# Projecting the second pair of value heads earlier and two key heads later in a fused attention and feed-forward kernel

## The chip, the cores and the metric

One Trainium2 chip, all 8 NeuronCores. The metric is device time in microseconds (us) of the slowest core, as the median of several executions.

## What is computed

One post-norm transformer block in fp32: x is 2 x 1024 x 512. Attention has 32 query heads and 8 key/value heads of 128 dims, rotary positions and a causal sliding window of 128 keys; then x = layernorm(x + attention(x)), and x = layernorm(x + ffn(x)), where the feed-forward part is a SiLU-gated pair of 512 x 1376 matrices with low-rank additions of rank 16.

```
q, k, v = x @ wq, x @ wk, x @ wv          # 32, 8 and 8 heads of 128
q, k = rope(q), rope(k)
scores = q k^T / sqrt(128), -max outside (j <= i and j > i - 128)
x = layernorm(x + softmax(scores) v @ wo)
x = layernorm(x + lora(silu(lora(x, w1)) * lora(x, w3), w2))
```

## The kernel before

Each core owns 256 tokens and sees the 128 before them. Cores 0 and 4 have nothing before them, for which a table "outside" rules those keys out. Every fp32 product is made of three matmuls of a split form (hi*hi, hi*lo, lo*hi): ScalarE writes the rounded half (w_hi, L738), VectorE the rest (w_lo, L963). Both halves of a weight chunk are made on the core. SyncE loads the chunks in the order of the list CHUNKS into five raw slots, and a slot is loaded again when the w_lo of its last chunk is done (L395).

The attention goes in 16 units u: key/value head g = u // 2 with its four query heads, and block b = u % 2 of 128 queries. The lists KEYS_AT, VALUES_AT and OUTS_AT say in which unit which projection is made; fills_of(u) turns them into "fills": a key head ("k", g) is 12 matmuls of 384 columns, two query heads ("q", n) are 24 of 256, a pair of value heads ("v", j, part) is 24 of 256 (12 for its short part). Ahead of the units come seven fills of the lead (u = -1), of which the last is key head 1. From the fourth fill on, two PSUM banks ps_proj take turns, so a fill waits until the fill two before it has been read (wait_bank).

TensorE's order is written out by hand. In unit u: turn_probs(u-1), the four transposes of the unit before into ps_pt (L532); score(u) (L522); the fills that are no values; output projections (ps_outs, L423 to L425); value fills; values(u-1), the product with the masked probabilities (ps_o). For the softmax of unit u, VectorE's row_max merges two key ranges (L1024), in a unit with b = 0 also applies "outside" (L1030), and takes the maximum (L1034); ScalarE's exponentials(u) follow (L773); VectorE's normalise(u) makes the reciprocals (L1039) and multiplies probs (L1041); turn_probs(u) in the next unit needs this. GpSimd rotates queries and keys (by_sin L905, rotate L921; ScalarE swaps the halves before at L758/L759 and VectorE makes by_cos at L1007/L1009) and makes the masked copies for values(u) (mask, L931), from pt_hi of ScalarE and pt_lo of VectorE. Each engine runs its list in order: a step that waits holds all behind it.

VectorE's order before: the lead drains each fill and splits a chunk behind most; then per unit: split_pt(u-1), split_o(u-2), row_max(u), drain of the key fill, first split, normalise(u), drain of the first other fill, second split, and so on. ScalarE: split_pt(u-1), split_o(u-2), first split, drain of the key fill, exponentials(u), then other drains and splits. GpSimd: mask(u-1), then by_sin and rotate of each fill. splits_by_period() deals the chunks out: 6 in the lead, 2 in each of units 0 to 2, then up to 3.

The lists that order this are these:

```
KEYS_AT = [-1, -1, 0, 1, 5, 7, 10, 13]
VALUES_AT = [(-1, -1), (2, 4), (8, 9), (12, 13)]
OUTS_AT = [3, 4, 5, 6, 7, 9, 10, 11, 12, 13, 14, 14, 15]
SPLIT_LIMITS = {-1: 6, 0: 2, 1: 2, 2: 2, UNITS - 1: 1}
```

## Time and profile before

| what | value |
|---|---|
| median of 3 runs | 247.7 us (247.38 to 247.75) |
| the profiled execution, its own time | 247.62 us |
| its span on the slowest core (core 7) | 245.9 us (the cores: 243.8 to 245.9 us) |
| busy: PE, DVE, ACT, POOL | 95%, 78%, 62%, 51% |
| HBM read | 34.5 MB, 142 GB/s over the span |

PE is TensorE, DVE is VectorE, ACT is ScalarE, POOL is GpSimd and SP is SyncE. All times within the span are in us from its start. A row of a timeline gives start, length, engine, line, operation, tiles and shapes; in brackets stands how long the engine idled ahead of it and on whom it waited. The ends of matmuls are modelled, so lengths of matmul work are better read from start to start.

### The profile page before, as it was taken

What the parts mean: (1) busy time and instruction counts of PE and PEld (TensorE: products, weight loads), DVE (VectorE), ACT (ScalarE), POOL (GpSimd) and SP (SyncE); (2) the same over time, 40 slices, a digit from 0 to 9 for tenths busy, and PEclk for the clock granted to TensorE, in tenths of its full rate; (3) what the DMA queues carried; (4) which work ended last, traced back from release to release, by engine and by line L of the source; (5) the groups of instructions that cost most, each with busy time, mean ns of one, the idle gap of its engine ahead of it and who ended that gap; (6) DMA issues with size and microseconds to landing.
All of it is one profiled execution on the core that took longest, in us unless ns stands there. A gap on an engine that the chain in (4) does not pass through costs nothing.

```text
span 245.9 us, 4353 instructions; the slowest of 8 cores (243.8 to 245.9 us)
## 1 busy us (share of the span) xinstructions
PE 233.6 (95%) x1558; PEld 210.9 (86%) x1558; DVE 191.4 (78%) x287; ACT 153.0 (62%) x330; POOL 126.3 (51%) x120
## 2 busy tenths in 40 slices
PE   7999969989999999999999999997999999999991
PEld 2989868988998989989989999886778999999981
DVE  2477997988989989979899887847587367777744
ACT  3486588488488396576874946617834365576542
POOL 0049999988679959948798659443300000000000
PEclk9999999999999999999999999999999999999998
DMA  5996744134445625553435510098971227970002
GB/s 158 296 294 190 191 151 141 75 111 148 129 139 157 196 67 172 167 174 131 109 99 175 153 66 4 32 248 246 234 278 43 88 65 209 251 260 13 0 0 85
DMA packets 12117, 35.30 MB, mean 144 GB/s; under 512 B 1472, under 2 KB 1856, under 8 KB 12096
## 3 DMA queue, kind: packets, MB, share of 16 engines
q1 hardware_dynamic: 11952, 34.90, 47.2%
q8 instruction: 12, 0.20, 0.3%
q10 hardware_dynamic: 144, 0.13, 0.2%
q14 instruction: 9, 0.07, 0.1%
HBM read 34.50 MB, written 0.52 MB: 142 GB/s over the span
## 4 chain that ended last, share of the span: by engine, by line
PE 64%; issue 5%; POOL 3%; DMA 3%; DVE 3%; ACT 2%; POOLq 0%; SPq 0%; ACTq 0%
PE ps_proj L425 9%; PE ps_proj L423 9%; PE ps_proj L424 9%; PE ps_outs L425 5%; PE ps_outs L423 5%; PE ps_outs L424 5%; PE ps_scores L522 5%; DMA w_raw<-weights 3%; PE ps_pt L532 3%; POOL masked L931 2%; PE ps_o L423 2%; PE ps_o L425 2%; PE ps_o L424 2%; PE ps_scores L423 2%; PE ps_scores L425 2%
## 5 line engine op out<-in xcount | busy, mean ns | idle before, releaser
L963 DVE TENSOR_TENSOR w_lo<-w_raw,w_hi 128x1024 fp32r<-128x1024 f32 (+1 forms) x54 | 77.3, 1440 | 9.6 <-ACT w_hi L738 9.4
L738 ACT ACTIVATE w_hi<-w_raw 128x1024 fp32r<-128x1024 f32 (+2 forms) x59 | 54.5, 947 | 7.6 <-DMA w_raw<-weights 7.2
L905 POOL TENSOR_TENSOR swapped<-swapped,cos_sin 128x512 f32<-128x512 f32 (+1 forms) x24 | 32.1, 1338 | 35.5 <-ACT swapped L759 35.5
L773 ACT ACTIVATE probs<-ps_scores,neg_max 128x128 f32<-128x128 f32 x64 | 22.6, 366 | 28.1 <-DVE neg_max L1034 28.1
L423 PE MATMUL ps_proj<-x_hi,w_hi 128*128 128x256 f32 (+1 forms) x128 | 38.7, 303 | 0.4 <-DVE w_lo L963 0.4
L425 PE MATMUL ps_proj<-x_hi,w_lo 128*128 128x256 f32 (+1 forms) x128 | 37.1, 290 | 0.0
L424 PE MATMUL ps_proj<-x_lo,w_hi 128*128 128x256 f32 (+1 forms) x128 | 37.1, 290 | 0.0
L931 POOL TENSOR_SCALAR_AFFINE_SELECT masked<-pt_hi 128x512 fp32r<-128x512 f32 x32 | 26.1, 839 | 13.6 <-ACT pt_hi L780 13.5
L921 POOL TENSOR_TENSOR q_rot<-by_cos,swapped 128x512 f32<-128x512 f32 x16 | 32.0, 1998 | 2.2
L423 PE MATMUL ps_outs<-w_hi,o_hi 128*128 128x512 f32 x64 | 25.8, 403 | 0.0
L425 PE MATMUL ps_outs<-w_hi,o_lo 128*128 128x512 f32 x64 | 25.4, 396 | 0.0
L424 PE MATMUL ps_outs<-w_lo,o_hi 128*128 128x512 f32 x64 | 25.3, 396 | 0.0
L423 PEld LDWEIGHTS ps_proj<-x_hi,w_hi 128*128 128x128 f32 x128 | 24.0, 188 | 0.8 <-DVE w_lo L963 0.8
L931 POOL TENSOR_SCALAR_AFFINE_SELECT masked<-pt_lo 128x512 fp32r<-128x512 f32 x32 | 24.2, 777 | 0.0
L424 PEld LDWEIGHTS ps_proj<-x_lo,w_hi 128*128 128x128 f32 x128 | 24.1, 188 | 0.0
L425 PEld LDWEIGHTS ps_proj<-x_hi,w_lo 128*128 128x128 f32 x128 | 24.0, 188 | 0.0
L522 PE MATMUL ps_scores<-k_rot,q_rot 128*128 128x160 f32 x128 | 20.1, 300 | 0.0
L758 ACT ACTIVATE swapped<-ps_proj 64x512 f32<-64x512 f32 (+1 forms) x23 | 12.9, 563 | 9.0 <-PE ps_proj L425 6.5
L522 PEld LDWEIGHTS ps_scores<-k_rot,q_rot 128*128 128x128 f32 x128 | 17.9, 190 | 0.1
L1041 DVE TENSOR_TENSOR probs<-probs,inv_sums 128x512 f32<-128x512 f32 x16 | 14.7, 919 | 0.5
L425 PEld LDWEIGHTS ps_outs<-w_hi,o_lo 128*128 128x128 f32 x64 | 12.0, 188 | 2.9
L423 PEld LDWEIGHTS ps_outs<-w_hi,o_hi 128*128 128x128 f32 x64 | 12.0, 188 | 2.7 <-DVE o_lo L963 0.4
(180 smaller groups left out, 600.7 us busy)
## 6 DMA issues: line engine op xcount, KB each, us to landing
w_raw<-weights SPq DMA_DIRECT2D x43, 512.0 KB, 4.0
w_raw<-weights SPq DMA_DIRECT2D x12, 256.0 KB, 4.5
w_raw_late<-weights SPq DMA_DIRECT2D x7, 320.0 KB, 4.0
x_raw<-x_cols SPq DMA_DIRECT2D x4, 384.0 KB, 6.0
w_raw_late<-weights SPq DMA_DIRECT2D x3, 512.0 KB, 4.5
w_raw<-weights SPq DMA_DIRECT2D x4, 320.0 KB, 5.1
w_raw_late<-weights SPq DMA_DIRECT2D x3, 256.0 KB, 3.5
rows<-x_rows SPq DMA_DIRECT2D x1, 512.0 KB, 4.9
```

The lines of the kernel that those rows point to most:

```text
L423: pe.matmul(out_, a[0], b[0], start=start, stop=False, skip_group_check=goes_on)
L424: pe.matmul(out_, a[0], b[1], start=False, stop=False, skip_group_check=goes_on)
L425: return pe.matmul(out_, a[1], b[0], start=False, stop=stop, skip_group_check=goes_on)
L522: mm = pe.matmul(scores[:, a, at * KEYS:(at + 1) * KEYS], q, k_rot[:, g, first_key:first_key + KEYS], start=True, stop=True)
L738: act.activation(w_hi[:, split_slot(chunk), 0:wide], raw(chunk, slice(0, P), slice(0, wide)), ACT.Copy).then_inc(w_hi_done, 1)
L758: act.activation(swapped[0:half, r % 2, 0:wide], ps[half:HEAD, 0:wide], ACT.Copy)
L773: e = act.activation(place, merged_row, ACT.Exp, bias=neg_max[:, s:s + 1], accum_out=sums[:, s:s + 1])
L905: pool.tensor_tensor(part, part, table, ALU.mult).then_inc(by_sin_done, 1)
L921: pool.tensor_tensor(place, *parts, ALU.add).then_inc(rotated, 1)
L931: pool.affine_select(out=masked[:, part + before, :].rearrange("p (h q) -> p h q", h=GROUP), in_=src[:, :, :], compare_op=ALU.is_ge, fill= ...
L963: dve.tensor_tensor(out_, full, hi, ALU.subtract).then_inc(done, 1)
L1041: dve.tensor_tensor(probs[:, :, :], probs[:, :, :], inv_sums[:, :].unsqueeze(2).broadcast_to([P, SUBS, P]), ALU.mult).then_inc(probs_done, 1)
```

## The change

The second pair of value heads is projected in units 0 and 1 in place of 2 and 4, key head 2 in unit 2 in place of 0 and key head 3 in unit 4 in place of 1. Fills up to unit 1 use the form of the lead, in which the two products with w_hi come first and only the third waits for w_lo. On VectorE, row_max(0) now stands in the lead ahead of the drain of key head 1 and of the last split; in units 0 and 1 normalise (on ScalarE exponentials) comes ahead of key drains, though no key fill is left in these two units. On GpSimd mask(0) stands between by_sin and rotate of the query fill of unit 0. "outside" becomes a table of floats that is added (0 or the lowest float) in place of a predicated copy, and the four reciprocals of a unit are kept in unused columns of the scores' PSUM bank in place of SBUF. From the splits of unit 3 on, the chunk order is the one of before: the chunks of the lead become q0, q1, q2, k1, q3, v1 (before: q0, q1, q2, k1, k2, q3), of unit 0 q4, k2 (k3, q4), of unit 1 q5, q6 (q5, v1), of unit 2 wo0, k3 (q6, wo0).

```diff
--- before.py
+++ after.py
@@ -57,8 +57,8 @@
 Q_FILLS = Q_HEADS // 2
 V_CHUNKS = KV_HEADS // 2
 LEAD = 3
-KEYS_AT = [-1, -1, 0, 1, 5, 7, 10, 13]
-VALUES_AT = [(-1, -1), (2, 4), (8, 9), (12, 13)]
+KEYS_AT = [-1, -1, 2, 4, 5, 7, 10, 13]
+VALUES_AT = [(-1, -1), (0, 1), (8, 9), (12, 13)]
 OUTS_AT = [3, 4, 5, 6, 7, 9, 10, 11, 12, 13, 14, 14, 15]
 OUT_PARTS = Q_HEADS // 2
 PAIRED = 4
@@ -113,6 +113,7 @@
 
 
 FILLS = [f for u in range(-1, UNITS) for f in fills_of(u)]
+LOW_LAST = sum(len(fills_of(u)) for u in range(-1, 2))
 FILL_NO = {f: n for n, f in enumerate(FILLS)}
 ROPE_NO = {f: n for n, f in enumerate([f for f in FILLS if f[0] != "v"])}
 V_NO = {f: n for n, f in enumerate([f for f in FILLS if f[0] == "v"])}
@@ -207,9 +208,8 @@
         w_hi = sb(ctx, "w_hi", [P, SPLIT_SLOTS, WIDE], f32r)
         w_lo = sb(ctx, "w_lo", [P, SPLIT_SLOTS, WIDE], f32r)
         id_sb = sb(ctx, "id_sb", [P, P])
-        outside_sb = sb(ctx, "outside_sb", [P, SUBS, P], i32)
+        outside_sb = sb(ctx, "outside_sb", [P, SUBS, P])
         merging_sb = sb(ctx, "merging_sb", [P, PAIR, SUB], i32)
-        none_before = sb(ctx, "none_before", [P, P])
         cos_sin = sb(ctx, "cos_sin", [P, 2, SEEN])
 
 
@@ -284,6 +283,8 @@
                        [(ps_out[1][:, 0:HALF], slice(0, HALF)), (ps_scores[:, BANK:BANK + HALF], slice(HALF, DIM))]]
         halves = [to for to, _ in down_places[1]]
         ps_turn, ps_low, ps_g, ps_low2 = ps_o, ps_pt, ps_pt, ps_o
+
+        inv_sums = ps_scores[:, PAIR * KEYS:PAIR * KEYS + SUBS]
         scores = ps_scores[:, :].rearrange("p (a c) -> p a c", a=SUBS // PAIR)
         pt_by_head = ps_pt[:, :].rearrange("p (s h q) -> p h s q", s=SUBS, h=GROUP)
 
@@ -481,7 +482,7 @@
 
                 kind, f, chunk = fill[0], FILL_NO[fill], fill[:2]
                 ps = fill_bank(f)
-                if f < len(fills_of(-1)):
+                if f < LOW_LAST:
                     pe.wait_ge(w_hi_done, CHUNK_NO[chunk] + 1)
                 else:
                     pe.wait_ge(w_split, plain_no(chunk) + 1)
@@ -496,17 +497,19 @@
                     sums = [(slice(h * width, (h + 1) * width),
                              [(w(chunk, slice((h * KD + k) * HEAD, (h * KD + k + 1) * HEAD)), x(k, tokens)) for k in range(KD)])
                             for h in range(2 if kind == "q" else 1)]
-                for cols, operands in sums:
-                    if f >= len(fills_of(-1)):
+                if f >= LOW_LAST:
+                    for cols, operands in sums:
                         for k, (a, b) in enumerate(operands):
                             mm = three(ps[:, cols], a, b, k == 0, k == KD - 1)
-                        continue
+                else:
 
                     for n, (a_part, b_part) in enumerate(((0, 0), (0, 1), (1, 0)) if kind != "v" else ((0, 0), (1, 0), (0, 1))):
                         if n == 2:
                             pe.wait_ge(w_split, plain_no(chunk) + 1)
-                        for k, (a, b) in enumerate(operands):
-                            mm = pe.matmul(ps[:, cols], a[a_part], b[b_part], start=(n, k) == (0, 0), stop=(n, k) == (2, KD - 1))
+                        for h, (cols, operands) in enumerate(sums):
+                            for k, (a, b) in enumerate(operands):
+                                mm = pe.matmul(ps[:, cols], a[a_part], b[b_part], start=(n, h, k) == (0, 0, 0),
+                                               stop=(n, h, k) == (2, len(sums) - 1, KD - 1))
                 mm.then_inc(fill_done, 1)
 
             def score(u):
@@ -845,9 +848,12 @@
                 for chunk in places[0]:
                     split_w(chunk)
                 keys, others = drains_of(u)
+                if u < 2:
+                    exponentials(u)
                 for fill in keys:
                     drain(fill)
-                exponentials(u)
+                if u >= 2:
+                    exponentials(u)
                 for fill in others[:1]:
                     drain(fill)
                 for chunk in places[1]:
@@ -946,11 +952,13 @@
                     by_sin(fill)
                     rotate(fill)
             for u in range(UNITS):
-                if u:
+                if u >= 2:
                     mask(u - 1)
                 for fill in fills_of(u):
                     if fill[0] != "v":
                         by_sin(fill)
+                        if fill == [f for f in fills_of(0) if f[0] != "v"][-1]:
+                            mask(0)
                         rotate(fill)
             mask(UNITS - 1)
             for call in range(BLOCKS):
@@ -1026,19 +1034,17 @@
                 dve.wait_ge(row_merged, u + 1)
                 if b == 0:
 
-                    dve.wait_ge(const_set, 3)
-                    dve.copy_predicated(all_rows, outside_sb[:, :, :].rearrange("p (a b) c -> p a b c", b=PAIR),
-                                        none_before[:, :].unsqueeze(1).unsqueeze(1).broadcast_to([P, SUBS // PAIR, PAIR, P])
-                                        ).then_inc(halo_masked, 1)
+                    dve.tensor_tensor(all_rows, all_rows, outside_sb[:, :, :].rearrange("p (a b) c -> p a b c", b=PAIR), ALU.add)\
+                        .then_inc(halo_masked, 1)
                     dve.wait_ge(halo_masked, u // BLOCKS + 1)
                 dve.tensor_reduce(neg_max[:, :].rearrange("p (a b) -> p a b", b=PAIR), all_rows, AX.X, ALU.max,
                                   negate=True).then_inc(max_done, 1)
 
             def normalise(u):
                 dve.wait_ge(exp_done, u + 1)
-                dve.reciprocal(inv_sums[:, :], sums[:, :]).then_inc(inv_done, 1)
+                dve.reciprocal(inv_sums, sums[:, :]).then_inc(inv_done, 1)
                 dve.wait_ge(inv_done, u + 1)
-                dve.tensor_tensor(probs[:, :, :], probs[:, :, :], inv_sums[:, :].unsqueeze(2).broadcast_to([P, SUBS, P]),
+                dve.tensor_tensor(probs[:, :, :], probs[:, :, :], inv_sums.unsqueeze(2).broadcast_to([P, SUBS, P]),
                                   ALU.mult).then_inc(probs_done, 1)
 
             def split_pt(u):
@@ -1131,28 +1137,39 @@
                     low(g_lo[:, i % G_SLOTS, :], gate[:, i % 2, :], g_hi[:, i % G_SLOTS, :].bitcast(f32), g_split)
 
             dve.memset(ones[:, :], 1.0).then_inc(ones_set, 1)
-            dve.memset(none_before[:, :], NEG).then_inc(const_set, 1)
             for k in range(KD):
                 split_x(k)
             split_w(SPLITS[-1][0])
             dve.wait_ge(rope_loaded, 16)
             for n, fill in enumerate(fills_of(-1)):
+                if n == len(fills_of(-1)) - 1:
+                    row_max(0)
                 drain(fill)
                 for chunk in splits_after(n):
                     split_w(chunk)
             for u in range(UNITS):
                 places = split_places(u)
-                if u:
+                keys, others = drains_of(u)
+                if u == 0:
+                    normalise(0)
+                    for fill in keys:
+                        drain(fill)
+                    for chunk in places[0]:
+                        split_w(chunk)
+                else:
                     split_pt(u - 1)
-                if u >= 2:
-                    split_o(u - 2)
-                row_max(u)
-                keys, others = drains_of(u)
-                for fill in keys:
-                    drain(fill)
-                for chunk in places[0]:
-                    split_w(chunk)
-                normalise(u)
+                    if u >= 2:
+                        split_o(u - 2)
+                    row_max(u)
+                    if u >= 2:
+                        for fill in keys:
+                            drain(fill)
+                    for chunk in places[0]:
+                        split_w(chunk)
+                    normalise(u)
+                    if u < 2:
+                        for fill in keys:
+                            drain(fill)
                 for fill in others[:1]:
                     drain(fill)
                 for chunk in places[1]:
@@ -1227,10 +1244,10 @@
     query = (np.arange(P) % SUB)[:, None, None]
     sub, slot = np.arange(SUBS)[None, :, None], np.arange(P)[None, None, :]
     slot = np.where(np.isin(sub, (1, 2)), (slot + P // 2) % P, slot)
-    outside = slot > sub * SUB + query
+    outside = np.where(slot > sub * SUB + query, np.float32(NEG), np.float32(0))
     key = np.arange(SUB)[None, None, :]
     merging = np.concatenate([key <= query, key > query], axis=1)
-    return rope, outside.astype(np.int32), merging.astype(np.int32), np.eye(P, dtype=np.float32)
+    return rope, outside, merging.astype(np.int32), np.eye(P, dtype=np.float32)
 
 
 def kernel(L0_attn_x, L0_attn_wq, L0_attn_wk, L0_attn_wv, L0_attn_wo, L0_ffn_w1, L0_ffn_w3, L0_ffn_w2,
```

Left out of the diff are the declaration of inv_sums in SBUF (removed) and two waits on const_set, which count 2 in place of 3.

## Rows read from the trace of the kernel before

**Rows 1.** The page, part 2: PE's busy tenths in 40 slices of 6.15 us.

```profile
PE   7999969989999999999999999997999999999991
```

**Rows 2.** The timeline of PE, from score(0) to the fills of unit 4.

```profile
24.59 1.33 PE L522 MATMUL ps_scores<-k_rot,q_rot 128*128 128x160 f32 x8
26.28 0.45 PE L423 MATMUL ps_proj<-x_hi,w_hi 128*128 128x384 f32 x1 [0.36 <-DVE w_lo L963]
...
33.73 0.66 PE L532 MATMUL ps_pt<-id_sb,probs 128*128 128x128 f32 x4 [2.12 <-DVE probs L1041]
...
35.21 0.45 PE L423 MATMUL ps_proj<-x_hi,w_hi 128*128 128x384 f32 x1
...
37.40 0.28 PE L423 MATMUL ps_proj<-x_hi,w_hi 128*128 128x256 f32 x1
...
40.23 0.39 PE L423 MATMUL ps_o<-masked,v_hi 128*128 128x512 f32 x1
...
50.08 0.50 PE L423 MATMUL ps_o<-masked,v_hi 128*128 128x512 f32 x1 [0.73 <-POOL masked L931]
...
51.58 0.60 PE L532 MATMUL ps_pt<-id_sb,probs 128*128 128x128 f32 x4
...
58.75 0.39 PE L423 MATMUL ps_o<-masked,v_hi 128*128 128x512 f32 x1
...
60.14 0.60 PE L532 MATMUL ps_pt<-id_sb,probs 128*128 128x128 f32 x4
60.58 1.25 PE L522 MATMUL ps_scores<-k_rot,q_rot 128*128 128x160 f32 x8
61.56 0.39 PE L423 MATMUL ps_proj<-x_hi,w_hi 128*128 128x256 f32 x1
```

**Rows 3.** The timeline of DVE, lead to unit 2.

```profile
13.16 1.23 DVE L963 TENSOR_TENSOR w_lo<-w_raw,w_hi 128x1024 fp32r<-128x1024 f32 x1 [1.50 <-ACT w_hi L738]
...
24.59 1.63 DVE L963 TENSOR_TENSOR w_lo<-w_raw,w_hi 128x512 fp32r<-128x512 f32 x1
...
28.38 0.28 DVE L1024 COPY_PREDICATED ps_scores<-merging_sb,ps_scores 128x128 f32<-128x128 int32 x1
28.70 1.19 DVE L1030 COPY_PREDICATED ps_scores<-outside_sb,none_before 128x512 f32<-128x512 int32 x1
...
32.20 0.17 DVE L1039 RECIPROCAL inv_sums<-sums 128x4 f32<-128x4 f32 x1
...
42.74 2.35 DVE L963 TENSOR_TENSOR w_lo<-w_raw,w_hi 128x1024 fp32r<-128x1024 f32 x1 [0.23 <-ACT w_hi L738]
```

**Rows 4.** The timeline of POOL, lead to unit 1.

```profile
24.41 1.26 POOL L905 TENSOR_TENSOR swapped<-swapped,cos_sin 128x512 f32<-128x512 f32 x1
...
34.97 2.09 POOL L921 TENSOR_TENSOR q_rot<-by_cos,swapped 128x512 f32<-128x512 f32 x1
37.01 1.22 POOL L931 TENSOR_SCALAR_AFFINE_SELECT masked<-pt_hi 128x512 fp32r<-128x512 f32 x2
```

**Rows 5.** The timeline of ACT: the first exponential of unit 0.

```profile
30.65 0.37 ACT L773 ACTIVATE probs<-ps_scores,neg_max 128x128 f32<-128x128 f32 x1 [0.99 <-DVE neg_max L1034]
```

**Rows 6.** The page, part 5, costliest groups: busy, mean ns | idle before, releaser.

```profile
L758 ACT ACTIVATE swapped<-ps_proj 64x512 f32<-64x512 f32 (+1 forms) x23 | 12.9, 563 | 9.0 <-PE ps_proj L425 6.5
```

**Rows 7.** Groups of DVE with shapes kept apart, columns as in rows 6.

```profile
L1009 DVE TENSOR_TENSOR by_cos<-ps_proj,cos_sin 128x512 f32<-128x512 f32 x16 | 11.0, 687 | 4.0 <-ACT swapped L759 4.0
```

**Rows 8.** The view of the tile probs: count, duration ns min/median/max, first and last start.

```profile
L1041 DVE TENSOR_TENSOR probs<-probs,inv_sums x16: 691/693/1306, 32.4 to 173.7; 128x512 f32<-128x512 f32 x16
```

**Rows 9.** Timelines of ACT and PE, units 14 and 15.

```profile
165.32 0.63 ACT L738 ACTIVATE w_hi<-w_raw 128x512 fp32r<-128x512 f32 x1 [5.21 <-DMA w_raw<-weights]
...
168.33 0.66 PE L532 MATMUL ps_pt<-id_sb,probs 128*128 128x128 f32 x4 [1.26 <-DVE probs L1041]
```

**Rows 10.** The view of the cores: span, mean granted TensorE clock.

```profile
core 0: 244.9 us, clock 0.998
...
core 7: 245.9 us, clock 0.996
```

More of the change, by code:

```diff
@@ L227, in attention_and_ffn @@
         sums = sb(ctx, "sums", [P, SUBS])
-        inv_sums = sb(ctx, "inv_sums", [P, SUBS])
         probs = sb(ctx, "probs", [P, SUBS, P])
@@ L860, in _ @@
             split_pt(UNITS - 1)
-            act.wait_ge(const_set, 3)
+            act.wait_ge(const_set, 2)
             act.activation(warm[:, :], minus_half[:, :], ACT.Silu)
@@ L937, in inverse_root @@
                 pool.wait_ge(var_done, call + 1)
-                pool.wait_ge(const_set, 3)
+                pool.wait_ge(const_set, 2)
                 pool.tensor_tensor(rstd0[:, call:call + 1], four_var[:, call:call + 1], minus_half[:, :], ALU.pow).then_inc(root_done, 1)
```

## The prediction

> **What bounds the kernel now.** First the page's slices: PE is at 9 tenths or more in 35 of 40, and in all between 55 and 166 us [rows 1], so it sets the end, and the change adds and removes no matmul. Only PE's idle time can be won. The slices below 9 say where to look: the start, 31 to 37, 49 to 55, 166 to 172 and the end. The change can reach the second and third. There the timeline of PE has four waits: 0.36 us for the w_lo of key head 2 and 2.12 us for probs in unit 0, a small one in unit 1, and 0.73 us for the masks of unit 1 [rows 2].
>
> The brackets understate it, since ends of matmuls are modelled, so I count from start to start. A key fill takes 37.40 - 35.21 = 2.19 us, a query fill 40.23 - 37.40 = 2.83 (and a two-block value fill, with the same 24 matmuls, as much), values() 60.14 - 58.75 = 1.39, the transposes 0.44, a score 0.98 [rows 2]. score(0) begins at 24.59 and frees PE at about 25.65 (its block is 0.08 longer than the later one) [rows 2]. From there to the transposes that open unit 3 at 51.58 [rows 2] PE works 2 x 2.19 (keys) + 4 x 2.83 (three queries, one value) + 2 x 1.39 + 2 x 1.42 = 21.3 us. The stretch is 25.9 us. So **4.6 us** is lost there, most of it the wait for probs.
>
> **Why probs is late.** VectorE's row_max(0) starts at 28.38, 2.7 us after the scores are there, since two w_lo stand ahead of it; it takes until 30.65, when the first exponential starts [rows 3, 5]. 1.5 us later the exponentials are done, and the reciprocals start at 32.20 [rows 3]; the multiplication after them is one of the long ones, up to 1.31 us against 0.69 [rows 8].
>
> **The change, part by part.** All engines run in order, so I set out the new order with old durations.
>
> *Fills.* After it PE does q3 and v(1,0) in unit 0, q4 and v(1,1) in unit 1, k2 and q5 in unit 2: 22.0 us up to unit 3, 0.65 more than before, given back in unit 4, where k3 takes the place of a value fill. Bytes and chunks up to unit 1 are the same; the DMA of q3 is now the fifth of the lead (512 KB for 256), v1's the sixth.
>
> *Lead, DVE.* w_lo(q3) takes k2's place at 24.59. That row took 1.63 us for half the columns, and POOL's by_sin ended at 25.67 [rows 3, 4]: it stood until then and did 512 columns in 0.55. 1024 columns then end at 25.67 + 1.1 = 26.8. row_max(0) follows. Before it took 2.27 us from merge to exponential with a predicated copy of 1.19 [rows 3, 5]. Now that is an addition of a PSUM and an SBUF operand, not in this trace; nearest is by_cos, the same kinds and size, 0.69 [rows 7]; upper bound the copy's 1.19, lower bound a little under 0.69. I take 0.69: row_max takes 1.75 and the exponentials start at 28.5, 2.1 us earlier, and end at 30.0. Behind it wait by_cos(k1) (28.9) and w_lo(v1) (1.23 us when alone [rows 3], 30.1). The first is a new wait for PE: v(1,0) needs k1's bank and starts at 28.95 in place of 28.5, **0.5 us** lost. The second is wanted only for the last third of v(1,0), at 30.8, by the new form of the low fills: no wait. The same form removes the wait ahead of the first fill (q3 starts at 25.65).
>
> *Unit 0.* normalise(0) starts at 30.1. Its multiplication now has one SBUF operand; I take the short 0.69, bounds 0.69 and 1.31 [rows 8], and end at 31.0. The reciprocals' write to PSUM is not in the trace; four elements, 0.17 us [rows 3], bounds 0.1 and 0.3. PE ends v(1,0) at 31.8, so probs has 0.8 us to spare: the wait of 2.12 is gone, and what is late next is by_cos(q3), which frees q4's bank. Ahead of it stands w_lo(q4), which ends at about 32.2, as rotate(k1) is on POOL until 31.1; so it is done at 32.8, and PE comes at 33.2.
>
> *POOL.* mask(0) now stands between by_sin(q3) and rotate(q3). Its second half wants pt_lo(0), DVE at 35.0, behind two w_lo and the drains of q3 and v(1,0); 1.2 us of masks [rows 4] and 2.1 of rotation [rows 4] end at 38.4. Who waits: score(2), at 40.7 on PE, and the swaps of k2 behind it. 2.3 us to spare. values(0), at 38.9, has its masks at 36.3.
>
> *Unit 1 and 2.* probs(1) is ready at 38.5 for 40.3; masks(1) at 44.8 for 46.7, so the wait of 0.73 goes too. Unit 2 is now short for VectorE: 7.8 us of PE work, while DVE drains k2 (two swaps of 0.56 [rows 6] after 43.9, by_cos at 45.6), makes w_lo(wo0) behind by_sin(k2) (47.1), and normalises: 48.0, where PE comes at 48.1. I book **0.2 us** of wait. From unit 3 on the splits are the same, and DVE idled between its steps there before.
>
> *Nothing.* The removed memset (0.2 us) lies at the start under the wait for x; later adds and multiplications are up to 0.3 us shorter each, but PE waits for none of them.
>
> **Sum.** 4.6 recovered, less 0.5, 0.2 and 0.05 for restarts: 3.85 us. 247.62 - 3.85 = 243.8 for the profiled execution, which stands 0.1 under the median: **243.9 us**. Against this speaks the Trainium skill, VectorE: DVE Perf Modes, section on the TRN2 errata: a VectorE instruction has a fixed cost of 120 cycles with a PSUM source against 58 from SBUF, an estimated 0.065 us more at 0.96 GHz. By that rule the multiplication would be 0.76 and the sum 243.9 + 0.07. The trace does not bear it out: by_cos from PSUM takes 687 ns, the SBUF form at its shortest 691 [rows 7, 8].
>
> **Rivals.** *A, the forecast* (62%), own range 243.1 (no wait left) to 244.8 (the copy's 1.19 and a long multiplication, 0.5 + 0.6, of which 0.2 is covered).
>
> *B, the DVE is late in units 1 and 2* (18%). Two w_lo of 1024 columns stand ahead of turn_probs(2), for which I took 1.75 and 1.6 us; the longest row is 2.35 [rows 3]. If both are held so long, the wait ahead of unit 3 grows by 1.35: 245.2, and to 246.0 if the masks then run late as well. For it: unit 2 has no spare time. Against: normalise no longer competes with POOL.
>
> *C, the order at v1's split* (5%). If rotate(k1) gets ahead of w_lo(v1) on the operands they compete for, w_lo(v1) ends 1.3 us later and both v(1,0) and turn_probs(0) wait some 0.5: 244.5 to 244.9. Rows 3 and 4 show DVE held by POOL and, in the 2.09 of rotate, the reverse. The Trainium skill, SBUF — State Buffer, section on who interferes with whom, says that the one that starts first keeps the shared ports for its instruction.
>
> *D, the burst of chunks at the end of the fills.* ACT stood 5.21 us for it on core 7 and PE 1.26; core 7 is 1.0 us longer than core 0 [rows 9, 10]. The slowest core pays this. With all cores closer together it may be 1 us worse (244.9, 5%) or not there (242.9, 5%).
>
> *E, the change does little* (2%): the probs wait only moves, to the bank wait of v(1,0) and q4; 247.3 to 248.1.
>
> *F, slower* (3%): mask(0) on POOL. rotate(q3) hangs on pt_lo(0). Each us by which VectorE reaches it later than 37.3 (35.0 and the 2.3 to spare) holds score(2) and all behind it one for one; from 37.3 + 3.85 = 41.2 the kernel is slower than before. At 42, which five w_lo held for 1.1 us each would give with a little more, it takes 248.5.
>
> **Range and chances.** The range takes A whole, B to 245.9, C and D: 242.7 to 245.9 holds about 86% by these cases, and 80% after a share for what I missed. A measurement of this kernel can tell about 0.2% (0.5 us) from no change. Faster: A to D, 95%, of which I keep 93%; same 3%; slower 4%.
>
> **What would show it.** Right: the reduce of unit 0 ends near 28.4, no wait of PE for probs in unit 0, 0.3 to 0.5 us ahead of the first value fill, the transposes that open unit 3 near 48.3 in place of 51.58, those of unit 4 3.3 us and of unit 5 3.9 us earlier than before; multiplications of probs all near 0.69. Wrong: waits over 0.5 us at turn_probs(0) or turn_probs(2) (B, C), score(2) waiting for q_rot (F), or the first units as said and a later wait, on w_raw, in their place (D).

## The result

The changed kernel takes 244.7 us (244.3 to 246.1) against 247.7 for the one before, as medians of the executions in which no die ran slower at a lower clock; over all executions, as the medians of the runs below are taken, it is 244.91 against 247.97. The ratio, here and below of the former alone, is 0.9887, 95% interval 0.9863 to 0.9911: 2.8 us less by the ratio, clear of the 0.2% that can be told. The profiled execution takes 244.50 us against 247.62; its span is 242.0 us on the slowest core, core 4. The forecast was 243.9.

The page of the changed kernel, its head and its parts 1 and 2, to be laid beside [rows 1]:

```profile
span 242.0 us, 4344 instructions; the slowest of 8 cores (241.1 to 242.0 us)
PE 233.6 (97%) x1558; PEld 212.1 (88%) x1558; DVE 186.1 (77%) x286; ACT 153.6 (63%) x330; POOL 119.9 (50%) x120
PE   7999999999999999999999999999999999999991
```

No slice between the first and the last is below 9 now. PE is as busy as before in us (233.6) in a span that is 3.9 us shorter: only idle time went.

The timeline of PE on core 4 of the changed kernel, beside [rows 2] (start, length, engine, line, operation; brackets: idle before, releaser):

```profile
24.56 1.32 PE L525 MATMUL ps_scores<-k_rot,q_rot 128*128 128x160 f32 x8
25.61 1.21 PE L511 MATMUL ps_proj<-x_hi,w_hi 128*128 128x256 f32 x8
...
29.00 1.19 PE L511 MATMUL ps_proj<-w_hi,x_hi 128*128 128x256 f32 x8 [0.31 <-DVE by_cos L1015]
...
31.92 0.60 PE L535 MATMUL ps_pt<-id_sb,probs 128*128 128x128 f32 x4
...
36.24 0.63 PE L511 MATMUL ps_proj<-w_hi,x_hi 128*128 128x256 f32 x4
...
37.66 0.39 PE L424 MATMUL ps_o<-masked,v_hi 128*128 128x512 f32 x1
...
39.04 0.60 PE L535 MATMUL ps_pt<-id_sb,probs 128*128 128x128 f32 x4
...
47.47 0.66 PE L535 MATMUL ps_pt<-id_sb,probs 128*128 128x128 f32 x4 [0.45 <-DVE probs L1047]
...
56.09 0.60 PE L535 MATMUL ps_pt<-id_sb,probs 128*128 128x128 f32 x4
...
66.71 0.49 PE L535 MATMUL ps_pt<-id_sb,probs 128*128 128x128 f32 x3
```

The 2.12 us for probs ahead of unit 1, the 0.36 for w_lo and the 0.73 for the masks are gone; 0.31 ahead of v(1,0) and 0.45 ahead of the transposes of unit 3 are what is left. Six of the eight cores have another wait in place of the first, as core 6:

```profile
24.67 1.32 PE L525 MATMUL ps_scores<-k_rot,q_rot 128*128 128x160 f32 x8 [0.47 <-POOL q_rot L927]
```

score(0) waits 0.47 there for the last rotated query.

The timeline of DVE on core 4, beside [rows 3]:

```profile
24.69 2.03 DVE L971 TENSOR_TENSOR w_lo<-w_raw,w_hi 128x1024 fp32r<-128x1024 f32 x1 [0.39 <-ACT w_hi L741]
...
26.96 0.70 DVE L1037 TENSOR_TENSOR ps_scores<-ps_scores,outside_sb 128x512 f32<-128x512 f32 x1
27.70 0.69 DVE L1040 TENSOR_REDUCE neg_max<-ps_scores 128x4 f32<-128x512 f32 x1
...
29.96 0.18 DVE L1045 RECIPROCAL ps_scores<-sums 128x4 f32<-128x4 f32 x1
30.18 0.69 DVE L1047 TENSOR_TENSOR probs<-probs,ps_scores 128x512 f32<-128x512 f32 x1
...
44.60 1.99 DVE L971 TENSOR_TENSOR w_lo<-w_raw,w_hi 128x1024 fp32r<-128x1024 f32 x1
46.52 0.17 DVE L1045 RECIPROCAL ps_scores<-sums 128x4 f32<-128x4 f32 x1
46.73 0.69 DVE L1047 TENSOR_TENSOR probs<-probs,ps_scores 128x512 f32<-128x512 f32 x1
```

The addition of the mask takes 0.70, in place of the copy's 1.19. The last three rows are the wait at unit 3: a w_lo of 1.99 us stands ahead of the reciprocals. The first exponential, on ACT's timeline, beside [rows 5]:

```profile
28.42 0.37 ACT L776 ACTIVATE probs<-ps_scores,neg_max 128x128 f32<-128x128 f32 x1 [0.73 <-DVE neg_max L1040]
```

It starts 2.2 us earlier than before. Then POOL's timeline (beside [rows 4]) and the view of the tile probs (beside [rows 8]: count, ns min/median/max), both of core 4:

```profile
34.96 1.22 POOL L937 TENSOR_SCALAR_AFFINE_SELECT masked<-pt_lo 128x512 fp32r<-128x512 f32 x2 [0.19 <-DVE pt_lo L971]
36.15 2.26 POOL L927 TENSOR_TENSOR q_rot<-by_cos,swapped 128x512 f32<-128x512 f32 x1
```

```profile
L1047 DVE TENSOR_TENSOR probs<-probs,ps_scores x16: 686/687/690, 30.2 to 168.9; 128x512 f32<-128x512 f32 x16
```

All 16 multiplications take 0.69 us now; before, the longest took 1.31 and the mean was 0.92.

**Where the time went.** On each kernel's slowest core (7 before, 4 after), by the starts of the first score, of the transposes that open unit 5, of the transposes of y's second block, and of the last matmul:

| from, to | before | after | difference |
|---|---|---|---|
| start to score(0) | 24.59 | 24.56 | -0.03 |
| to the transposes that open unit 5 | 45.51 | 42.15 | -3.36 |
| to the second transposes of y | 119.91 | 118.54 | -1.37 |
| to the last matmul | 50.54 | 51.52 | **+0.98** |
| to the end | 5.35 | 5.23 | -0.12 |
| span | 245.90 | 242.00 | -3.90 |

The first term is the change's. Most of the second is core 7's wait of 1.26 [rows 9]; none of the other seven cores before has it, and no core after. The typical core gained less than the slowest: the medians of the eight spans are 244.6 and 241.6. The fourth was not in the forecast: no instruction of that stretch was edited. It is these rows of PE's timelines, before (core 7) and after (core 4):

```profile
190.01 0.66 PE L568 MATMUL ps_o<-id_sb,rows 128*128 128x128 f32 x4 [0.39 <-ACT rows L794]
...
240.55 0.28 PE L672 MATMUL ps_scores<-w_hi,low_stack 128*128 128x256 f32 x1
```

```profile
185.25 0.66 PE L571 MATMUL ps_o<-id_sb,rows 128*128 128x128 f32 x4 [0.28 <-ACT rows L797]
...
236.77 0.28 PE L675 MATMUL ps_scores<-w_hi,low_stack 128*128 128x256 f32 x1
```

All eight cores of each kernel agree within 0.16 (50.5 to 50.65 before, 51.5 after), at a granted clock of 1.00 in both. No longer wait explains it: on every core of both kernels PE's timeline shows one wait in this stretch, the one ahead of its first row, and it is shorter after. Each matmul takes a little longer: from one start to the next, the 120 matmuls into ps_proj there take 115.0 ns on average before and 117.4 after, on every core within 0.1. Of the 3.9 us of span, 3.12 are in the execution's own time: 2.5 us lie outside the slowest core's span in place of 1.7; other executions have 1.7 to 3.0.

### The profile page after: what moved, and what is told of

The parts are those of the page before. It is cut to its first block, busy times and chain, and to the rows that moved or that the text cites. A ratio compares the mean times of both kernels' runs of the same rounds, so it can differ in the third digit from the quotient of the medians.

```text
span 241.8 us, 4344 instructions; the slowest of 8 cores (241.1 to 242.0 us)
## 1 busy us (share of the span) xinstructions
PE 233.7 (97%) x1558; PEld 212.4 (88%) x1558; DVE 184.6 (76%) x286; ACT 154.0 (64%) x330; POOL 120.9 (50%) x120
## 4 chain that ended last, share of the span: by engine, by line
PE 76%; DVE 9%; issue 6%; POOL 4%; ACT 4%; POOLq 0%; DVEq 0%
PE ps_proj L424 9%; PE ps_proj L425 9%; PE ps_proj L426 9%; PE ps_outs L425 6%; PE ps_outs L424 6%; PE ps_outs L426 6%; PE ps_scores L525 6%; DVE w_lo L971 3%; PE ps_pt L535 3%; PE ps_o L426 2%; PE ps_o L424 2%; PE ps_o L425 2%; PE ps_scores L434 2%; PE ps_scores L424 2%; PE ps_scores L425 2%
## 5 line engine op out<-in xcount | busy, mean ns | idle before, releaser
L971 DVE TENSOR_TENSOR w_lo<-w_raw,w_hi 128x1024 fp32r<-128x1024 f32 (+1 forms) x54 | 74.9, 1397 | 9.8 <-ACT w_hi L741 9.7
L424 PE MATMUL ps_proj<-x_hi,w_hi 128*128 128x256 f32 (+1 forms) x112 | 34.0, 304 | 0.0
L425 PE MATMUL ps_proj<-x_lo,w_hi 128*128 128x256 f32 (+1 forms) x112 | 32.7, 292 | 0.0
L426 PE MATMUL ps_proj<-x_hi,w_lo 128*128 128x256 f32 (+1 forms) x112 | 32.7, 292 | 0.0
L937 POOL TENSOR_SCALAR_AFFINE_SELECT masked<-pt_hi 128x512 fp32r<-128x512 f32 x32 | 23.6, 761 | 15.7 <-ACT pt_hi L783 15.5
L937 POOL TENSOR_SCALAR_AFFINE_SELECT masked<-pt_lo 128x512 fp32r<-128x512 f32 x32 | 21.5, 694 | 0.0
L425 PEld LDWEIGHTS ps_proj<-x_lo,w_hi 128*128 128x128 f32 x112 | 21.1, 188 | 0.0
L424 PEld LDWEIGHTS ps_proj<-x_hi,w_hi 128*128 128x128 f32 x112 | 21.1, 188 | 0.0
L426 PEld LDWEIGHTS ps_proj<-x_hi,w_lo 128*128 128x128 f32 x112 | 21.0, 188 | 0.0
L783 ACT ACTIVATE pt_hi<-ps_pt 128x512 fp32r<-128x512 f32 x16 | 9.5, 596 | 13.5 <-PE ps_pt L535 13.4
```

Of the source, the lines that this page charges most:

```text
L424: pe.matmul(out_, a[0], b[0], start=start, stop=False, skip_group_check=goes_on)
L425: pe.matmul(out_, a[0], b[1], start=False, stop=False, skip_group_check=goes_on)
L426: return pe.matmul(out_, a[1], b[0], start=False, stop=stop, skip_group_check=goes_on)
L783: act.activation(pt_hi[:, :, :].bitcast(f32r).rearrange("p h (s q) -> p h s q", s=SUBS), pt_by_head, ACT.Copy)\
L937: pool.affine_select(out=masked[:, part + before, :].rearrange("p (h q) -> p h q", h=GROUP), in_=src[:, :, :], compare_op=ALU.is_ge, fill= ...
L971: dve.tensor_tensor(out_, full, hi, ALU.subtract).then_inc(done, 1)
```

## The experiments

Three chips were used, one for each group below; comparisons are within a group. "Attention" is the time from score(0) to the transposes that open unit 5 (before 45.52, changed 41.97 on six cores), "feed-forward" the one from y's second transposes to the last matmul, at clock 1.00.

### Group 1: where the extra microsecond comes from

The change takes two tiles out of SBUF, none_before (512 bytes a partition) and inv_sums (32 with its padding), so all that is allocated behind them moves down by 544 bytes. Counted by the sizes of the tiles, x's and y's parts begin at 64 modulo 128 before and at 32 after.

**e1_layout_of_before**, the changed kernel with two tiles that nothing uses:

```diff
+        sb(ctx, "unused_none", [P, P])
...
+        sb(ctx, "unused_sums", [P, SUBS])
```

> The changed kernel with two unused SBUF tensors (32 and 512 bytes a partition) where inv_sums and none_before stood, so that every SBUF address is the one of before; no instruction differs. The stretch of the feed-forward part from the transposes of the second half of y to the last matmul took 50.5 us before and 51.5 us after, with the same instructions. Theory A (the addresses of the operands changed the pace of matmuls): 50.5 us again, kernel time 1.0 us under the changed kernel, about 243.5 us. Theory B (it comes from the schedule or from the state in which the stage begins): 51.5 us, about 244.5 us.

**e2_32_bytes**, with the second of these tiles only (32 bytes; again 64 modulo 128):

> The changed kernel with one unused tensor of 32 bytes a partition behind sums, so that all that follows starts 32 bytes later, at multiples of 64 as before; the 512 bytes of none_before stay away. Theory A in its narrow form (a start that is no multiple of 64 bytes costs TensorE 3 to 4 ns a matmul in the feed-forward part): 50.5 us for that stretch and 243.5 us. If it is another property of the address (the 512 bytes): 51.5 us and 244.5 us.

**e3_before_shifted**, the kernel before with the same line behind its inv_sums (96 modulo 128):

> The kernel of before with one more unused tensor of 32 bytes behind inv_sums; no instruction differs. Theory A: the feed-forward stretch grows from 50.5 to 51.5 us and the kernel is 1.0 us slower than before, ratio 1.004. Theory B: ratio 1.000, stretch 50.5 us.

**e4_reciprocals_in_sbuf**, the changed kernel with the reciprocals in SBUF (96 modulo 128):

```diff
+        inv_sums = sb(ctx, "inv_sums", [P, SUBS])
+        sb(ctx, "unused_sums", [P, SUBS])
...
-        inv_sums = ps_scores[:, PAIR * KEYS:PAIR * KEYS + SUBS]
```

> The changed kernel with its reciprocals in SBUF again, in 64 bytes so that what follows keeps the changed kernel's place within 64 bytes. Theory of the prediction (the second SBUF operand makes the multiplication of probs compete with POOL): some multiplications of 1.2 to 1.3 us in place of 0.69, DVE busy 3 us more, the waits of PE at the transposes of units 1 and 3 grow from 0 and 0.5 us to at most 0.1 and 1.1, kernel 0.2 to 0.7 us slower than the changed one. Rival (off the path): no change of the time, waits within 0.1 us.

Measured: e1 246.0 us (0.9816 of before, 0.9768 to 0.9865), e2 245.84 (0.9808, 0.9779 to 0.9836), e3 250.83 (0.9993, 0.9964 to 1.0023), e4 248.05 (0.9890, 0.9858 to 0.9921). Before was 250.79 on this chip, where the granted clock of the cores averaged 0.91 to 1.00 between 24 and 52 us. PE's timelines, core 6 of e1 and core 5 of e3, both at full clock in the feed-forward part:

```profile
184.95 0.66 PE L573 MATMUL ps_o<-id_sb,rows 128*128 128x128 f32 x4 [0.39 <-ACT rows L799]
...
235.47 0.28 PE L677 MATMUL ps_scores<-w_hi,low_stack 128*128 128x256 f32 x1
```

```profile
188.29 0.66 PE L569 MATMUL ps_o<-id_sb,rows 128*128 128x128 f32 x4 [0.27 <-ACT rows L795]
...
240.31 0.28 PE L673 MATMUL ps_scores<-w_hi,low_stack 128*128 128x256 f32 x1
```

Feed-forward: 50.5 to 50.65 in e1 and e2 on the cores at full clock, 52.0 in e3 and in e4. So the place of the tiles decides, and no instruction does: e3 differs from the kernel before by 32 unused bytes and has a stretch 1.5 us longer.

The whole time of e3 did not follow: it is the same as before's, and its interval leaves out the 1.0 us more that were expected. The granted clock stands against it. In the feed-forward part it was 0.81 for some 15 us on cores 0 to 3 of e1 and on cores 2 and 3 of e2 (a mean of 0.95, and 52.8 to 53.1 us for the stretch), and 1.00 throughout on all cores of e3 and e4. The kernel before has no trace on this chip, but 52 of its 96 core means over the span are at 0.980 or less, and none of e3's 72. So on this chip the faster stretch came with a lower clock on some cores; why is open, and that the place of the tiles changes the whole time is shown by groups 2 and 3 alone.

e4 against e2 is also the test of the reciprocals in PSUM. The view of the tile probs and PE's timeline, core 6 of e4:

```profile
L1048 DVE TENSOR_TENSOR probs<-probs,inv_sums x16: 691/1178/1360, 30.0 to 171.4; 128x512 f32<-128x512 f32 x16
```

```profile
40.43 0.66 PE L536 MATMUL ps_pt<-id_sb,probs 128*128 128x128 f32 x4 [0.34 <-DVE probs L1048]
...
49.63 0.55 PE L536 MATMUL ps_pt<-id_sb,probs 128*128 128x128 f32 x3 [1.08 <-DVE probs L1048]
```

The median multiplication is 1.18 us in place of 0.69, PE waits at two sets of transposes, and the attention takes 44.0 us against 42.0 (medians of the cores; on cores 4 and 5, close to full clock in both, 44.0 against 41.7). So the small tile in PSUM is worth 2 us there, much more than the 0.2 to 0.7 expected. Of the 16 multiplications on this core the nine long ones (1.12 to 1.36) each began while a GpSimd instruction ran, and the seven of 0.69 met none; on core 4 of the changed kernel nine met one, and none took longer for it. In the kernel before only six were long: it is in the new order that most of them meet GpSimd.

### Group 2: the parts of the change

**e5_changed_again**, the changed kernel, for this chip.

> The changed kernel, unaltered, as the measure for the others of this chip. All theories: ratio to before 0.986 to 0.991, feed-forward stretch 51.5 us at full clock, first transposes of unit 3 near 47.4 us.

244.95 us (0.9869, 0.9845 to 0.9893); attention 42.0, feed-forward 51.5, as in the first profile.

**e6_multiples_of_128**: `sb(ctx, "unused_sums", [P, 24])` behind sums, so that x's and y's parts begin at 0 modulo 128.

> The changed kernel with 96 unused bytes behind sums, so that x and y start at multiples of 128 bytes (before: 64 more than one; changed: 32 more, stretch 51.5; kernels shifted once more: 96 more, stretch 52.0). If the residue within 64 bytes alone sets the pace: feed-forward stretch 50.5 us. If it is the one within 128 bytes: another value than 50.5, below it or above.

245.83 us (0.9905, 0.9881 to 0.9929): slower than e5 by 0.9. Feed-forward 51.9 (51.5 in e5), attention 42.2 (42.0), and the stretch between them 118.6 (118.2). Multiples of 128 are no remedy.

**e7_first_maximum_back**: row_max(0) behind the lead's last drain and split.

```diff
-                if n == len(fills_of(-1)) - 1:
-                    row_max(0)
...
                 if u == 0:
+                    row_max(0)
                     normalise(0)
```

> The changed kernel with row_max(0) in unit 0 again, behind the drain of key head 1 and the split of the second value pair. Theory of the prediction: the maximum then ends 1.7 us later or so (by_cos 0.55 and w_lo 1.2 ahead of it), exponentials end at 31.5, probs at 32.4, so PE waits 0.8 to 1.2 us at the transposes of unit 1 and not ahead of the first value fill (0.3 us less): net 0.4 to 0.9 us slower than the changed kernel. Rival (the early maximum is the whole gain): the 2.1 us of before come back.

PE's timeline, core 6:

```profile
32.10 0.66 PE L535 MATMUL ps_pt<-id_sb,probs 128*128 128x128 f32 x4 [0.52 <-DVE probs L1047]
...
48.65 0.66 PE L535 MATMUL ps_pt<-id_sb,probs 128*128 128x128 f32 x4 [1.07 <-DVE probs L1047]
```

246.41 us (0.9944, 0.9918 to 0.9970), 1.5 above e5 and above what was expected; attention 43.3 (44.4 on cores 5 and 7, where the first of these waits is 1.65). The place of the first maximum is worth 1.3 us: PE is 0.7 later at the transposes that open unit 1, and 0.6 more at those of unit 3, where it waits 1.07.

**e8_fills_back**: the two lists of before.

```diff
-KEYS_AT = [-1, -1, 2, 4, 5, 7, 10, 13]
-VALUES_AT = [(-1, -1), (0, 1), (8, 9), (12, 13)]
+KEYS_AT = [-1, -1, 0, 1, 5, 7, 10, 13]
+VALUES_AT = [(-1, -1), (2, 4), (8, 9), (12, 13)]
```

> The changed kernel with the lists KEYS_AT and VALUES_AT of before, all else as changed (early maximum, reciprocals in PSUM, added table, form of the low fills). Theory of the prediction (the longer value fills cover the chain of probs and the smaller count of keys frees DVE and POOL): PE waits 0.3 to 0.8 us at turn_probs(0), and 0.5 us or so for the masks in unit 2; 0.5 to 1.5 us slower than the changed kernel. Rival (the order of the softmax steps does all): same time within 0.3 us.

PE's timeline, core 6:

```profile
27.96 1.18 PE L511 MATMUL ps_proj<-x_hi,w_hi 128*128 128x256 f32 x8 [0.38 <-DVE by_cos L1015]
...
38.09 0.51 PE L424 MATMUL ps_o<-masked,v_hi 128*128 128x512 f32 x1 [0.68 <-POOL masked L937]
...
48.30 0.50 PE L424 MATMUL ps_o<-masked,v_hi 128*128 128x512 f32 x1 [1.34 <-POOL masked L937]
```

246.92 us (0.9953, 0.9932 to 0.9973), 2.0 above e5, more than expected; attention 44.1. With the keys back in units 0 and 1 GpSimd has a key and a query to rotate in each, and its masks come 0.68 and 1.34 us late. Value fills need no rotation: that is what moving them forward is worth. e7 and e8 give back 1.3 and 2.1 of the 3.5 us. Such prices of taking one part out don't add up to the gain: with e4's 2.0 and the 0.7 of e12 below they make 6.1 us. The parts need each other, and no share of the 3.5 belongs to one alone.

### Group 3: what is left

**e9_feed_forward_aligned**: `sb(ctx, "unused_rows", [P, 8])`, 32 bytes, behind the tile rows. y's parts begin at 64 modulo 128, x's stay at 32.

> The changed kernel with 32 unused bytes behind the rows table, so that the tensors behind it, y's parts among them, start at 64 modulo 128 bytes as in the kernel before, while x's parts stay at 32. Theory (the pace of the feed-forward matmuls goes with where their operands lie): the stretch from the transposes of y to the last matmul falls from 51.5 to 50.5 us at full clock, the attention is as in the changed kernel, and the time is 1.0 us below it, about 243.8. Rival (what matters is the place of x's parts, or of something ahead of rows): the stretch stays at 51.5 and the time at 244.9.

PE's timeline, core 4:

```profile
184.59 0.66 PE L572 MATMUL ps_o<-id_sb,rows 128*128 128x128 f32 x4 [0.29 <-ACT rows L798]
...
235.13 0.28 PE L676 MATMUL ps_scores<-w_hi,low_stack 128*128 128x256 f32 x1
```

50.54 us, on all cores 50.5 to 50.7, and 115.0 ns from start to start for the matmuls into ps_proj: the full microsecond is back with x's parts left where the change put them. One execution can be compared, 243.73 us, so the time has no interval; seven of its cores had spans of 240.3 to 241.2, against 241.1 to 242.0 of the changed kernel.

**e10_normalise_ahead_of_split**: e9, and DVE's order in unit 2:

```diff
-                    for chunk in places[0]:
+                    for chunk in places[0] if u != 2 else []:
                         split_w(chunk)
                     normalise(u)
+                    for chunk in places[0] if u == 2 else []:
+                        split_w(chunk)
```

> The run with the 32 bytes behind rows, and in unit 2 VectorE's normalisation of the probabilities ahead of its split of the fill of that place. Theory (the 0.4 to 0.5 us that TensorE waits before the transposes of unit 2 is VectorE's order, the split standing ahead of the multiplication): the wait falls to 0.1 or less and the time is 0.3 to 0.5 us below the run with the 32 bytes alone, about 243.4. Rival (the multiplication's other operand, from ScalarE's exps and GpSimd's sums, is no earlier than the split's end): the wait stays or returns one unit later, and the time is the same within 0.2.

Timelines of DVE and PE, core 6:

```profile
44.00 0.55 DVE L1016 TENSOR_TENSOR by_cos<-ps_proj,cos_sin 128x384 f32<-128x384 f32 x1
45.66 0.18 DVE L1046 RECIPROCAL ps_scores<-sums 128x4 f32<-128x4 f32 x1 [1.11 <-ACT probs L777]
45.88 0.69 DVE L1048 TENSOR_TENSOR probs<-probs,ps_scores 128x512 f32<-128x512 f32 x1
46.48 1.22 DVE L972 TENSOR_TENSOR w_lo<-w_raw,w_hi 128x1024 fp32r<-128x1024 f32 x1
```

```profile
46.65 0.63 PE L536 MATMUL ps_pt<-id_sb,probs 128*128 128x128 f32 x4
```

243.13 us (0.9791, 0.9761 to 0.9822), the fastest median here. DVE idles 1.11 us for the exponentials, starts the multiplication 0.9 us earlier than in the changed kernel, and the split behind it takes 1.22 in place of 1.99. PE does not wait at unit 3; attention 41.5 against e9's 42.0. By stages, 1.0 us comes from the 32 bytes and 0.5 from the order; e11 below, which is as fast as the changed kernel, took 244.70 on this chip, 1.6 more.

**e11_low_parts_up_front**: `LOW_LAST = len(fills_of(-1))`, the late wait for the low parts kept for the lead alone.

> The changed kernel with the low parts of the fills of units 0 and 1 in the form of the kernel before (only those ahead of the first unit use the late form). Theory (the late form covers the low split of q(3), k(1) and v(1) behind the two products that do not need it): TensorE waits before q(3) and before v(1,0) for their low parts, 0.3 to 1.2 us in sum, and the transposes of unit 2 come later by that, less the 0.5 us of wait that stands there. Time 245.1 to 245.9. Rival (the low parts are there in time in either form): turns within 0.1 us of the changed kernel's, time 244.9.

PE's timeline, core 6:

```profile
29.61 0.39 PE L424 MATMUL ps_proj<-w_hi,x_hi 128*128 128x256 f32 x1 [0.70 <-DVE w_lo L971]
```

244.70 us (0.9869, 0.9842 to 0.9897), attention 42.0 (42.7 on core 5): no loss, against the 0.2 to 1.0 us expected. PE does wait 0.7 us for v1's low part and comes 1.0 and 0.65 us later to the transposes that open units 1 and 2, but those of unit 3 have no wait left and start where they did. The late form hides a wait that would only have taken the place of another.

**e12_mask_by_predicate**: "outside" as a predicated copy again.

```diff
-                    dve.tensor_tensor(all_rows, all_rows, outside_sb[:, :, :].rearrange("p (a b) c -> p a b c", b=PAIR), ALU.add)\
-                        .then_inc(halo_masked, 1)
+                    dve.wait_ge(const_set, 3)
+                    dve.copy_predicated(all_rows, outside_sb[:, :, :].rearrange("p (a b) c -> p a b c", b=PAIR),
+                                        none_before[:, :].unsqueeze(1).unsqueeze(1).broadcast_to([P, SUBS // PAIR, PAIR, P])
+                                        ).then_inc(halo_masked, 1)
...
```

With it the tile none_before, its memset, its count in const_set and the table of integers are back.

> The changed kernel with the outside mask as a predicated copy from a tile of large negative numbers again in place of the addition, the addresses behind kept at 32 modulo 128. Theory (this part is off the path: VectorE has room in the units behind the first, and in unit 0 the mask is done before GpSimd is): VectorE's mask costs 0.1 to 0.5 us more in each unit, TensorE's turns are within 0.2 us, and the time is 244.9 to 245.2. Rival (the first maximum waits for VectorE's mask): the exponentials of unit 0 start 0.3 to 0.5 us later, the probabilities of units 0 to 2 as much, and the time is 0.4 us or more above the changed kernel's.

Timelines of DVE and PE, core 5:

```profile
25.89 0.97 DVE L1039 COPY_PREDICATED ps_scores<-outside_sb,none_before 128x512 f32<-128x512 int32 x1
...
42.47 1.12 DVE L1039 COPY_PREDICATED ps_scores<-outside_sb,none_before 128x512 f32<-128x512 int32 x1
```

```profile
47.60 0.66 PE L536 MATMUL ps_pt<-id_sb,probs 128*128 128x128 f32 x4 [0.97 <-DVE probs L1050]
```

Every execution had cores at a lower granted clock (two in one of them, six or all eight in the others; 0.81 from 52 to 212 us on core 0 of the profiled one), so its 263.8 us say nothing of the edit. Cores 4 and 5 of the profiled one had full clock in both stretches: attention there is 42.7 against 42.0, and feed-forward 51.5. So the rival was nearer, though not in its place. The copies take 0.97 and 1.12 us against 0.70. With both of them PE is 0.2 later at the transposes that open unit 1 and 0.7 later at those of unit 3, where the wait grows to 0.97.

## Why the prediction was right, and where it was not

**The bound and the lost 4.6 us: right.** The gain is PE's idle time in units 0 to 2 and nothing else there. The attention came out 3.4 to 3.55 us shorter, where 3.85 was booked.

**Why probs was late, and the new start: right.** Forecast and measured on core 4: w_lo(q3) done 26.8 and 26.7, exponentials from 28.5 and 28.42, reciprocals 30.1 and 29.96, wait ahead of v(1,0) 0.5 and 0.31, rotate(q3) done 38.4 and 38.41. e7 and e8 show that the early maximum and the moved fills are both needed, e4 that the reciprocals in PSUM are.

**The size of v(1,1): wrong, without effect on the sum.** I counted 24 matmuls, 2.83 us; it is the short part, 12 matmuls, 37.66 - 36.24 = 1.42. So the work up to unit 3 is 20.5 us and not 22.0. The transposes that open unit 3 came at 47.47, not 48.3, and those of unit 4 4.05 us earlier than before, not 3.3. Unit 4 then took 0.65 longer than before, where the forecast had it 0.65 shorter. By unit 5 it cancels: 3.4 to 3.55 earlier against 3.9. That the sum held is because it counted the lost time of the kernel before, where v(1,1) lies behind unit 3, and not the work of the new order.

**The booked waits: too small by 0.3 to 0.5.** Up to unit 3, 0.75 us were booked as lost, and 1.1 to 1.3 were. The wait ahead of unit 3 is 0.45 (0.2 booked; up to 1.1 on two cores of e5). The two query fills in the late form take 2.90 to 2.94 us against 2.83, and on core 6 the last value fill of unit 1 and the product behind it take 0.3 more than their work. The reason given for unit 3 held, a w_lo held by GpSimd: 1.99 us (1.5 was allowed for). This is B's mechanism at a fraction of its price, and e10 shows that it was DVE's order.

**The shape of the low fills: wrong in its worth.** "The same form removes the wait ahead of the first fill", and covers w_lo(v1), is what happens, but e11 shows that it adds nothing to the time.

**The mask and the reciprocals.** 0.69 was taken for the addition; it is 0.70. "Later adds ... PE waits for none of them" was wrong for unit 2: by e12 the adds are worth 0.7 us, most of it at the transposes of unit 3. The short 0.69 for the multiplication held in all 16 cases. So did the choice between row and rule: a multiplication with its second operand in PSUM takes 686 to 690 ns, with both in SBUF 691 at least. The fixed cost that the Trainium skill (VectorE: DVE Perf Modes, section on the TRN2 errata) gives for a PSUM source, 120 cycles against 58, is not in these rows. What PSUM brings is on the other side: in e4 the SBUF form takes up to 1360 ns beside GpSimd, while the PSUM form keeps its 686 to 690 there.

**Where the forecast's other microsecond went.** 243.9 counted only what the edits do to the order of the work. "Nothing" was the step that missed: taking the tiles out cost 1.0 us, by the addresses of what lies behind them. Against that, D's good end came true, for which the forecast had 5%: core 7's 1.26 us went. No experiment here shows that the change did it, and one of eight cores had it in one execution, so it has to pass for luck. The slowest core's span has 1.26 us from it, which is more than the 1.0 of the addresses. Something else helped that the forecast didn't look at. On cores 2 and 5 of the kernel before, PE's idle 2.12 us were followed by a lower granted clock, half of full speed for some 3 us. The view of windows, core 2 (us, busy by engine with counts, PEclk, DMA share, GB/s):

```profile
33.00:37.00 4.00, 3.70 (x15) 3.71 (x16) 3.18 (x6) 2.56 (x3) 3.84 (x3) 0.57 0.50 150
```

Their attention took 46.4 to 46.5 us in place of 45.52. The forecast went by cores 0 and 7 alone. No core of the changed kernel shows it: in the compared executions of it (the first series and e5) none had a mean clock under 0.993, while on e5's chip 19 of the 56 core spans of the kernel before had one of 0.987 to 0.989, and were 0.7 us longer at the median (245.3 against 244.6). Since the slowest core sets the time, this may be worth some tenths. Idle time stood ahead of such a fall elsewhere too: 2.07 us on core 4 of e3, 1.90 on core 1 of e10. But most cores with the 2.12 us had no fall, and on the chip of group 1 e1 and e2 had 0.81 in the attention without such a wait of PE, so how much of it the change took away is not shown.

**The other rivals.** C did not occur: w_lo(v1) took 1.22 us on cores 4 and 6. E and F neither: rotate(q3) ended at 38.41, and score(2) started at 39.48.

## What to carry to other kernels

Cut the idle time of the engine that sets the end by asking which of its inputs is late, and move work that needs no third engine (here value fills, which GpSimd doesn't rotate) to where that engine is short. Then compare a stretch that the change leaves alone, start to start: if it has another length, look at what moved in memory before looking at the order. Count the instructions of every moved fill, the short ones too, and read the clock of all cores, not of the slowest alone.

## What the hardware showed beyond this

The pace of matmuls that nothing holds up depends here on where tiles in SBUF begin. The same 50 us of feed-forward work took 50.5 us with y's parts at 64 modulo 128 bytes, 51.5 at 32, 51.9 at 0 and 52.0 at 96, each within 0.2 us on all cores at full clock, in 13 kernels. From start to start, the 120 matmuls into ps_proj took 115.0, 117.4, 119.3 and 120.5 ns on average in these four places. The attention hardly showed it: unit 4 took 10.6 us at 64 and 32, 10.7 at 0 and 96. y's parts and what is allocated behind them moved together, so which of these tiles matters, and why, stays open.

Two engines that meet on SBUF don't share the loss evenly. DVE and POOL on core 4 of the changed kernel, around w_lo(q3) (its own row is above):

```profile
24.37 1.27 POOL L911 TENSOR_TENSOR swapped<-swapped,cos_sin 128x512 f32<-128x512 f32 x1
```

and the same two on core 6:

```profile
24.47 1.22 DVE L971 TENSOR_TENSOR w_lo<-w_raw,w_hi 128x1024 fp32r<-128x1024 f32 x1 [0.40 <-ACT w_hi L741]
```

```profile
24.48 2.37 POOL L911 TENSOR_TENSOR swapped<-swapped,cos_sin 128x512 f32<-128x512 f32 x1
```

On core 4 POOL starts at 24.37, takes its short 1.27, and DVE, from 24.69, stands 2.03. On core 6 DVE is first, by 0.01 us, and takes 1.22, while POOL takes 2.37. This agrees with the Trainium skill (SBUF — State Buffer, section on who interferes with whom), by which the one that starts first keeps the shared ports for its instruction. On core 4 PE waits 0.31 for by_cos, on core 6 it had waited 0.47 for a rotation that POOL ended late by an earlier loss of this kind; at unit 5 the two are within 0.2 us of each other from score(0).
